# A decoder layer on one core: experts on sorted tokens in plain f32, and causal masks in another form

**Profile.** The page is one execution under the profiler, slowest core; times in us unless marked ns, Lnnn a source line. Parts: engine busy times, 40 slices in busy tenths (PEclk is TensorE's granted clock), DMA queues, the critical chain, the costliest instruction groups (busy, mean ns, idle before and its releaser), DMA issues.

```text
span 357.0 us, 6002 instructions
## 1 busy us (share of the span) xinstructions
PE 311.2 (87%) x2408; PEld 217.4 (61%) x2408; DVE 224.0 (63%) x401; ACT 107.3 (30%) x152; POOL 75.8 (21%) x77
## 2 busy tenths in 40 slices
PE   1694989898999799977977699999999999999991
PEld 0253735554556688866654446667667778777781
DVE  0638688758265964988478977672356645475255
ACT  0001023365584122211122035444883431111100
POOL 6000000199812434496045000000000000010001
PEclk9976588999999899996999789999999999999998
DMA  5356015560000000000264524203500000001001
GB/s 147 61 152 184 16 27 154 196 199 12 4 2 0 2 0 1 3 0 0 67 182 121 164 52 131 69 10 106 205 2 0 2 0 0 2 0 47 14 0 59
DMA packets 18516, 21.35 MB, mean 60 GB/s; under 512 B 4169, under 2 KB 15113, under 8 KB 18233
## 3 DMA queue, kind: packets, MB, share of 16 engines
q1 hardware_dynamic: 15440, 18.23, 17.3%
q10 hardware_dynamic: 3049, 2.74, 3.2%
HBM read 9.49 MB, written 1.05 MB: 30 GB/s over the span
## 4 chain that ended last, share of the span: by engine, by line
PE 58%; DVE 17%; issue 11%; POOL 6%; DMA 3%; ACT 2%; ACTq 2%; POOLq 0%; DVEq 0%
PE slot L903 13%; PE slot L977 6%; PE slot L1012 5%; PE attn_out L1039 5%; PE slot L938 5%; PE slot L989 5%; PE attn_out L903 4%; PE turned_ps L903 4%; POOL probs L540 3%; PE slot L953 3%; DMA bv_sb<-bv 3%; DVE neg_max L738 2%; PE slot L1141 2%; DVE xn L810 2%; PE turned_ps L1055 2%
## 5 line engine op out<-in xcount | busy, mean ns | idle before, releaser
L584 ACT ACTIVATE probs<-slot 128x1024 f32<-128x1024 f32 x64 | 48.2, 809 | 44.1 <-PE slot L989 43.8
L515 POOL TENSOR_TENSOR rstd<-shifted,minus_half 128x2 f32<-128x2 f32 (+1 forms) x10 | 7.9, 786 | 197.3 <-DVE shifted L712 197.3
L738 DVE TENSOR_REDUCE neg_max<-slot 128x4 f32<-128x1024 f32 x32 | 39.1, 1222 | 14.7 <-PE slot L989 13.8
L657 ACT ACTIVATE probs<-slot 128x512 f32<-128x512 f32 (+1 forms) x24 | 17.8, 740 | 87.8 <-PE slot L903 87.8
L977 PE MATMUL slot<-ks,qs 99*128 99x128 bf16 x384 | 31.0, 237 | 7.3 <-DVE neg_max L742 3.4
L977 PEld LDWEIGHTS slot<-ks,qs 99*128 99x128 bf16 x384 | 25.1, 106 | 16.8 <-issue 4.6
L854 DVE TENSOR_TENSOR probs<-probs,slot 128x512 f32<-128x512 f32 x16 | 11.0, 687 | 34.2 <-PE turned_ps L903 25.6
L1012 PE MATMUL slot<-qs,ks 102*128 102x128 bf16 (+1 forms) x240 | 27.3, 255 | 3.6 <-DVE full L682 1.4
L1039 PE MATMUL attn_out<-probs,v 128*32 128x128 f32 (+1 forms) x512 | 27.0, 331 | 0.0
L903 PE MATMUL slot<-xh_h,w_l 128*128 128x512 f32 x64 | 25.2, 394 | 0.0
L1012 PEld LDWEIGHTS slot<-qs,ks 102*128 102x128 bf16 x240 | 15.0, 98 | 13.2 <-issue 4.0
(11 more groups left out here) (156 smaller groups left out, 682.0 us busy)
## 6 DMA issues: line engine op xcount, KB each, us to landing
qs<-parts SPq DMA_DIRECT2D x33, 128.0 KB, 2.4
ks<-parts SPq DMA_DIRECT2D x24, 128.0 KB, 2.4
w_raw<-w_ffn SPq DMA_DIRECT2D x8, 384.0 KB, 5.1
qs<-late_parts SPq DMA_DIRECT2D x9, 128.0 KB, 2.7
X<-x_tok SPq DMA_DIRECT2D x1, 1024.0 KB, 5.1
ctx_sb<-ctx_t SPq DMA_DIRECT2D x1, 1024.0 KB, 5.0
out<-X SPq DMA_DIRECT2D x4, 256.0 KB, 2.5
qs<-max_parts SPq DMA_DIRECT2D x48, 4.0 KB, 1.7
```

Of the source, the lines that this page charges most:

```text
L584: release(act.activation(probs[:, (n - 1) % BUFFERS, banks], slot_of(step)[:, banks], ACT.Exp, scale=SM_SCALE), step)
L657: act.activation(silu[:, n % 2, 0:width], slot_of(step)[:, 0:width], ACT.Silu) \
L738: ins = dve.tensor_reduce(neg_max[:, n % 2, HEADS + h:HEADS + h + GROUP], src[:, 0:2 * HALF].rearrange("p (c h k) -> p h c k", c=2, h=GROU ...
```

**Old kernel.**

| | before |
|---|---|
| median of 3 runs, us | 358.21 |
| lowest and highest, us | 357.16, 360.8 |
| the profiled execution, us | 358.81 |
| its span, us | 357.0 |
| mean granted TensorE clock, share of full | 0.934 |
| TensorE matmul busy, us | 311.2 |
| VectorE busy, us | 224.0 |
| ScalarE busy, us | 107.3 |
| GpSimd busy, us | 75.8 |

**Task.**

```python
x = layernorm(x + attention1(x))        # 16 query heads, 4 key heads, head width 16, rope, causal
# experts: E = 4, F = 256, the same matrix ctx[e] serves as Wg, Wu and Wd
tid = clip(token_ids, 0, 12499)         # token_ids are drawn from 13 to 99985
expert_ids = minimum(tid // 3125, 3)
for e in range(4):
    g = silu(x @ ctx[e].T)
    y = (g * (x @ ctx[e].T)) @ ctx[e].T
    out = where(expert_ids == e, y, out)
x = layernorm(x + out)
# FFN block: residual + mlp, where mlp's gate is modulated by tanh(attention2(rmsnorm(x)) @ A)
h = rmsnorm(x); attn = attention2(rmsnorm(x))      # 16 heads, causal
gate = silu(h @ W_in.T + 0.1 * tanh(attn @ A) * (h @ A) @ B)
x = layernorm(x + x + (gate * (h @ W_up.T)) @ W_down.T)
```

**Change tried.**

- Each half of the tokens is sorted by expert. TensorE counts the tokens of each expert (ROUTE), GpSimd computes each token's place, and writes the normed rows with indirect transfers into a buffer in DRAM of 7 slots of 128 rows (SCAT); every slot belongs to one expert. The slots are fetched (FETCH), and for every pair of slots TensorE transposes (XT), multiplies with the slot's expert (HX), transposes (HT) and multiplies again (DX), in plain f32, with the expert's number in a register of TensorE. The result is stored in DRAM and gathered back by place (GATH). Silu becomes tanh and two products on VectorE.
- The causal mask of S is 29 penalty rows for blocks of 9 tokens in the contraction, which fill it up to 128 rows; the four masking matmuls of S go. The mask of ST is one product of a whole 128x512 tile on each diagonal bank, and ST's contraction is 99 rows.
- PSUM is six banks, each handed out by itself; S and ST give and take their banks in two parts.
- ORDER is new as a whole; only the part of the experts is shown.

```diff
-BLOCK = 64
-MASK_ROWS = SEQ // BLOCK - 1
-MAX_ROW = STACK + MASK_ROWS
+MAX_ROW = STACK
+WITH_MAX = STACK + PARTS
+BLOCK = 9
+DIAGONAL = 2.0 ** 4
+STEP = 2.0 ** 13
+RUN = 4 * HALF
 BUFFERS = 3
 EARLY = 2
 DMA_DONE = 16
 COPIES = 3
+SLOTS = HT + EXPERTS - 1
+PAIRS = (SLOTS + 1) // 2
...
+def banks_needed(step):
+    if step[0] in SCORES:
+        return 2, 1
+    return (2 if step[0] in ("TR", "HID", "MOD") or step[:2] == ("V", 1) else 1,)
...
+            first = min(range(BANKS - n + 1), key=lambda f: max(last[f + j][0] for j in range(n)))
...
-    NORM ln2 0; DOWN moe 1 0; MULT moe 1 2; HID moe 1 3; DOWN moe 1 1; TR xn 0; MULT moe 1 3; DOWN moe 1 2;
+    XT 0 0; SCAT 1; EVAC 0 3 0; XT 0 1; PV 0 3 1; HX 0 0; XT 0 2; HX 0 1; PV 0 3 2; PV 0 3 3; EVAC 0 3 1;
+    TURN 0 3 0; HT 0 0; XT 0 3; HT 0 1; RSTD ln1 2; TURN 0 3 1; HX 0 2; HX 0 3; FETCH 0; NORM ln1 2; YT 0 3;
+    SCAT 2; DX 0 0; WO 0 3; RSTD ln1 3; NORM ln1 3; HT 0 2; SCAT 3; DX 0 1; HT 0 3; DX 0 2; DX 0 3; GATH 0;
+    REGS 1; RSTD ln2 0; XT 1 0; HX 1 0; WOA; FETCH 1; GATH 1; HT 1 0; XT 1 1; XT 1 2; DX 1 0; NORM ln2 0;
+    TR xn 0; HX 1 1; XT 1 3;
...
+                if step[0] == "FETCH":
+                    u = step[1]
+                    sp.wait_ge(scattered[u], HT * DMA_DONE)
+                    if u:
+                        sp.wait_ge(y_stored[u - 1], PAIRS * DMA_DONE)
+                    for p in range(PAIRS):
+                        s = slots_of_pair(p)
+                        rows = slice(P * s[0], P * (s[-1] + 1))
+                        sp.dma_start(xs[:, s[0]:s[-1] + 1, :], x_sorted[u][rows, :].rearrange("(s p) d -> p s d", p=P)) \
+                            .then_inc(fetched[u, p], DMA_DONE)
+                if step[0] == "DX":
+                    _, u, p = step
+                    s = slots_of_pair(p)
+                    released(sp, step)
+                    rows = slice(P * s[0], P * (s[-1] + 1))
+                    sp.dma_start(y_sorted[u][rows, :].rearrange("(s p) d -> p s d", p=P), xs[:, s[0]:s[-1] + 1, :]) \
+                        .then_inc(y_stored[u], DMA_DONE)
...
+            def route():
+                released(pool, ("ROUTE",))
+                within = counts[:, 0, :].rearrange("p (e u t) -> p e u t", e=EXPERTS, u=HALVES)
+                tiles = counts[:, 1, :].rearrange("p (e u t) -> p e u t", e=EXPERTS, u=HALVES)
+                link(pool.memset(total[:], 0.0))
+                for t in range(HT):
+                    link(pool.tensor_tensor(rank[:, :, :, t], within[:, :, :, t], total[:], ALU.add))
+                    link(pool.tensor_tensor(total[:], total[:], tiles[:, :, :, t], ALU.add))
+                link(pool.tensor_scalar(full_slots[:], total[:], 0.0, None, ALU.is_gt))
+                for j in range(1, HT):
+                    link(pool.tensor_scalar(more_slots[:], total[:], float(P * j), None, ALU.is_gt))
...
+                link(pool.tensor_copy(place[:], place_f[:].rearrange("p u t -> p (u t)")))
+                link(pool.iota(slot_no[:], pattern=[[1, SLOTS]], base=0, channel_multiplier=0))
+                link(pool.tensor_copy(slot_f[:], slot_no[:]))
+                for u in range(HALVES):
+                    for e in range(1, EXPERTS):
+                        into = expert_f if e == 1 else passed
+                        link(pool.tensor_scalar(into[:, u, :], slot_f[:], first[0:1, e, u:u + 1], None, ALU.is_ge))
+                        if e > 1:
+                            link(pool.tensor_tensor(expert_f[:, u, :], expert_f[:, u, :], passed[:, u, :], ALU.add))
+                pool.tensor_copy(expert_of[:], expert_f[:].rearrange("p u s -> p (u s)")).then_inc(routed, 1)
+                pool.wait_ge(routed, 1)
 
             for step in PLAN:
...
+                if kind == "SCAT":
+                    i = step[1]
+                    pool.wait_ge(norm_ready, NTH["NORM", "ln1", i])
+                    pool.wait_ge(sorted_cleared, HALVES * DMA_DONE)
+                    for t in norm_tiles("ln1", i):
+                        pool.indirect_dma_start(x_sorted[i // 2][:, :], bass.IndirectOffsetOnAxis(ap=place[:, t:t + 1], axis=0),
+                                                X[:, t, :], None).then_inc(scattered[i // 2], DMA_DONE)
+                if kind == "GATH":
+                    u = step[1]
+                    pool.wait_ge(y_stored[u], PAIRS * DMA_DONE)
+                    if u:
+                        filled(pool, ("TR", "xn", u - 1))
+                    for j, t in enumerate(norm_tiles("ln2", u)):
+                        pool.indirect_dma_start(xn[:, j, :], None, y_sorted[u][:, :],
+                                                bass.IndirectOffsetOnAxis(ap=place[:, t:t + 1], axis=0)) \
+                            .then_inc(gathered[u], DMA_DONE)
...
-                if kind == "HID" and step[1] == "moe":
-                    _, _, u, e = step
-                    n = NTH[step]
-                    pool.wait_ge(silu_ready, n)
-                    pool.wait_ge(masks_ready, 1)
-                    s = silu[:, n % 2, :].rearrange("p (f n) -> p f n", f=2)
-                    for f in range(2):
-                        pool.tensor_tensor(s[:, f, :], s[:, f, :], masks[:, e, cols_of(u)], ALU.mult) \
-                            .then_inc(masked_ready, 1)
...
+            def mask_rows_to(dst, rows, n):
+                return act.dma_start(dst.bitcast(F32).rearrange("p (c n) -> p c n", n=RUN // 2),
+                                     rows.unsqueeze(1).broadcast_to([P - STACK, n, RUN // 2]))
+            def masks_of_half(u):
+                mask_rows_to(qs[STACK:P, u].rearrange("p h n -> p (h n)"), mask_rows[0:P - STACK], 4) \
+                    .then_inc(in_masks[u], DMA_DONE)
+                mask_rows_to(ks[STACK:P, u, 0:KV_HEADS].rearrange("p h n -> p (h n)"), mask_rows[P - STACK:], 1) \
+                    .then_inc(in_masks[u], DMA_DONE)
+            masks_of_half(0)
...
+                if kind == "HX":
+                    _, u, p = step
+                    n, width = NTH[step], EF * len(slots_of_pair(p))
+                    filled(act, step)
+                    if n > 2:
+                        filled(act, step_at("HT", n - 2))
+                    act.activation(gate[n % 2][:].rearrange("p s n -> p (s n)")[:, 0:width], banks_of(step)[:, 0:width],
...
+                if kind == "DX":
+                    _, u, p = step
+                    s = slots_of_pair(p)
+                    filled(act, step)
+                    release(act.activation(xs[:, s[0]:s[-1] + 1, :].rearrange("p s n -> p (s n)"),
+                                           banks_of(step)[:, 0:D * len(s)], ACT.Copy), step)
...
+                if kind == "HX":
+                    _, u, p = step
+                    n, width = NTH[step], EF * len(slots_of_pair(p))
+                    dve.wait_ge(gate_ready, n)
+                    h, src = gate[n % 2][:].rearrange("p s n -> p (s n)")[:, 0:width], banks_of(step)[:, 0:width]
+                    link(dve.scalar_tensor_tensor(out=h, in0=h, scalar=1.0, in1=src, op0=ALU.add, op1=ALU.mult))
...
-                for bank, (qt, kt) in enumerate(((1, 0), (1, 1), (0, 0))):
-                    if bank == 2:
-                        take_bank_2(step)
-                    for j in range(GROUP):
-                        h = GROUP * g + j
-                        at = HALF * bank + P * j
-                        ins = mm(dst[:, at:at + P], qs[0:MAX_ROW, u, h, c + P * qt:c + P * (qt + 1)],
-                                 ks[0:MAX_ROW, u, kv(a, h), c + P * kt:c + P * (kt + 1)],
-                                 start=j == 0, stop=bank == 0 and j == GROUP - 1, skip_group_check=True)
-                give(mask_blocks(dst, (1, 2), causal_q), step)
-            def mask_blocks(dst, banks, triangles):
-                for bank in banks:
-                    heads = dst[:, HALF * bank:HALF * (bank + 1)].rearrange("p (h n) -> p h n", h=GROUP)
-                    for at in range(0, P, BLOCK):
-                        s = slice(at, at + BLOCK)
-                        ins = mm(heads[s, :, s], ident16[:, s], triangles[:], start=False, stop=True,
-                                 skip_group_check=True, tile_position=(0, at))
-                return ins
+                for part, tiles in enumerate((((1, 0), (1, 1)), ((0, 0),))):
+                    if part:
+                        dst = take(step, part)
+                    for bank, (qt, kt) in enumerate(tiles):
+                        for j in range(GROUP):
+                            h = GROUP * g + j
+                            at = HALF * bank + P * j
+                            ins = mm(dst[:, at:at + P], qs[:, u, h, c + P * qt:c + P * (qt + 1)],
+                                     ks[:, u, kv(a, h), c + P * kt:c + P * (kt + 1)],
+                                     start=j == 0, stop=j == GROUP - 1, skip_group_check=True)
+                    give(ins, step)
...
```

(156 more changed lines are left out.)

474 lines of the change are left out of this document (225 added, 249 removed).

**Predicted.** TensorE was taken to bound the kernel wherever the change acts. 358 - 11 (masks) - 13 (experts) - 3 (waits) - 5 (banks) + 8 (way through DRAM) = 334 us; the forecast was 333 us, between 320 and 347.

**Outcome.** Faster: a run takes 4.1% less time than it did.

The changed kernel takes 344.09 us (median of 4 runs, 341.23 to 345.98) against 357.74 for the kernel before in the same comparison. The ratio is 0.9591, with a 95% interval of 0.9516 to 0.9665: faster, by 13.6 us. The profiled execution took 345.98 us, with a span of 343.9 and a mean granted TensorE clock of 0.931.

A forecast was written before the change was run, and what follows sets the result against it.

The forecast's parts named there:

- masks: Maximum steps of the scores: the four masking matmuls in each of 32 steps go, 13 us of TensorE, 11 us credited.
- experts: Expert block on TensorE: sorted form takes 34 us where the split form takes 47 us, 13 us off.
- fewer waits: Waits of 150 to 170 us shrink as VectorE loses splits and multiplies and GpSimd the masks: 3 us off.
- finer banks: PSUM banks handed out one by one and earlier half-step releases: perhaps 5 us off.
- the way through DRAM: Expert block: scatter, fetch, store, gather and expert numbers loaded into registers, partly hidden by attention work: 8 us charged.
- The rival of the forecast: GpSimd's routing delays first scores, indirect transfers idle TensorE some 15 us a half: about 366 us; slower by over 1%, 0.07.

**Why the prediction was right in its direction and 11 us too low.**

The prediction was 333 us, between 320 and 347, and 344.09 was measured: 13.6 us less than before, where 25 were forecast. The main cause of the gain is that TensorE has less to do: it is busy for 278.4 us instead of 311.2. The main cause of the shortfall is that it waits more: it idles for 65.5 us instead of 45.8. The forecast credited 24 us of TensorE's work (11 for masks, 13 for experts) and, as its gains of 3 us (fewer waits) and 5 (finer banks) and its charge of 8 (the way through DRAM) cancel, no more idle time. The profiles have 32.8 us less work and 19.7 us more idle time, and so a span 13.1 us shorter.

- **Masks, 11 us credited of 13 us of masking matmuls.** The work was right: the score steps with their masks take 12.6 us less of TensorE. The credit was too high. With masking matmuls put back the kernel took 353.09 us, 9.0 more, and they took 20.3 us of TensorE there, so 9.0 is the most that they are worth and 5.6 an estimate.
- **Experts, 13 us off TensorE.** Right: the block's instructions take 38.6 us instead of 52.1, so 13.5 less. Both numbers are above the forecast's 34 and 47, as part of the work ran at the low clock; at the full one it would be 33.4 and 48.7, an estimate from the granted clock over these instructions. Leaving the block out saved 38.4 to 42.2 us in the kernel before, but only 19.2 in the changed one, less than its own 38.6 us of work: without the block TensorE's other work took 8.2 us longer, at a lower clock, and TensorE idled 5 us more.
- **The charge of 8 us for scatter, fetch, gather and registers.** Too small: without the indirect transfers the kernel was 6.7 us faster, and without the expert numbers in TensorE's registers 5.1 us, so 11.8 if the two add up, which no run tried. The rival of the forecast, that GpSimd's routing holds up the first scores, was real, but at 5 us and not enough to end on the other side: of the 9.9 us wait, VectorE's maxima would have taken 3.1 anyway.
- **The start, put at nothing.** The forecast counted the penalty rows as free because TensorE does not pay for them, and left out their load. The 640 KB for the first half are loaded beside x, and the first matmul starts at 10.7 us instead of 7.8. With that load held until x had landed the kernel took 339.45 us, 4.6 us less.
- **The new order, and the finer banks with 5 us credited.** The order was not priced at all. It brings a hole of 9.5 us, where the third score step of attention 2 waits for queries still on their way to the stack, behind twelve transfers that SyncE issues in 7.7 us. Moving 4.3 us of TensorE's work into the hole gave nothing (346.99 us). What the order costs and what the banks give was not tried apart: it stays open.

So the step that failed is the idle time. The three parts of it that runs show come to 16.4 us (6.7, 5.1 and 4.6, if they add up) where 8 were charged, and the masks gave at least 2 less than credited; that would cover the 10 us between the forecast's sum of 334 and 344. The forecast came as near as it did by some luck: TensorE's busy time fell by another 6.7 us in work that the change did not cut, in part at a better clock (V of attention 1 took 4.0 us instead of 7.3), and the forecast had not counted on that.

The granted clock makes holes dearer, though it does not part the two kernels (0.934 before, 0.931 after, as means). After a hole of 6 us the rows show 0.50 (1.2 GHz) from 132 to 144 us, so that hole costs more than its own length. The Trainium skill, page "TensorE: Matmul & The Clock Gate", section "What's actually happening", says that the throttled state is the default and activity releases it. The trace agrees in this, with 0.69 granted over the hole's last 4 us. The full clock came back only 14.7 us after work had begun again, and with the scatter and gather left out 5.4 us after; what made the difference is not shown.

For the start, the Trainium skill, page "DMA: Bandwidth & Descriptors", section "Issuing engines are not separate DMA queues", says that transfers started by different engines run on the same DMA engines and interleave. The runs agree: the penalty rows are issued by ScalarE and x by SyncE, and x took 9.4 us to land beside them against 6.6 before, and 5.9 with the penalty rows held back.

**What to carry to other kernels.**

Price the parts that a change does not speak of: a constant that takes work off TensorE has to be loaded, and at the start of a kernel it is loaded beside the first operands; hold it back until they have landed. Forecast TensorE's idle time as well as its work: here the work of both blocks was forecast within 1 us, and the waits that the change brought took back more than half of it. A block taken out tells what it adds to the time and not how much work it is: 38.6 us of expert work were worth 19.2, as the rest waited longer without it. A hole in TensorE that is filled with other work pays only if TensorE bounds what comes behind it.

**What the runs showed of the hardware that I had not expected.**

Loading seven numbers from SBUF into TensorE's registers takes some 5 us, in which no matmul starts: the numbers were written at 39.0 us and the next matmul came at 44.2, though with no numbers to load the same matmuls came at 36.4. Issuing one stacked term on SyncE takes about 0.64 us (six in 3.82 us), so the last of six leaves 3.2 us after the first; and the last transfer of six took 3.85 us to land beside the gathers, against a median of 2.4 in the kernel before. An indirect transfer of 128 rows holds GpSimd for 1.0 us and lands 2.7 us (scatter) or 3.9 us (gather) after its issue.
